# More products of zeros in TensorE's early gaps, and the second chunk's dbl moved ahead of the first sum

**Profiler page.** How to read it: one execution, slowest core, us unless ns; L and a number is a source line. 1 busy time by engine, 2 the same in 40 slices (tenths; PEclk the granted TensorE clock), 3 DMA queues, 4 the chain that set the end, 5 groups by cost and what they waited for, 6 DMA issues and landing times. The chain is left out here.

```text
span 179.4 us, 2627 instructions; the slowest of 8 cores (169.0 to 179.4 us)
## 1 busy us (share of the span) xinstructions
PE 140.5 (78%) x784; PEld 84.7 (47%) x784; DVE 132.8 (74%) x236; ACT 125.5 (70%) x289; POOL 132.0 (74%) x110
## 2 busy tenths in 40 slices
PE   6779998798984739978429949598849999897960
PEld 1438766446643415635215645165317357553840
DVE  4546481563765798986799974699998989977673
ACT  3555422419999856899859597965789767967662
POOL 2499941335967998999999999999999696750100
PEclk9999999755799765969975975579975599999997
DMA  5915481002899579503689200125400000000101
GB/s 72 291 38 136 109 204 61 0 11 74 219 228 224 122 220 236 167 7 64 155 227 239 55 0 5 56 75 129 114 0 0 0 4 5 25 5 0 44 2 44
DMA packets 10288, 16.43 MB, mean 92 GB/s; under 512 B 2593, under 2 KB 7458, under 8 KB 10274
## 3 DMA queue, kind: packets, MB, share of 16 engines
q1 hardware_dynamic: 10274, 16.27, 36.3%
HBM read 13.67 MB, written 2.59 MB: 91 GB/s over the span
## 5 line engine op out<-in xcount | busy, mean ns | idle before, releaser
L1339 DVE TENSOR_TENSOR_SCAN st<-dec,st 128x996 f32<-128x996 f32 (+2 forms) x40 | 73.7, 1859 | 13.5 <-ACT dec L978 12.8
L1175 POOL TENSOR_TENSOR yc<-st,bc_rep 128x992 f32<-128x992 f32 (+2 forms) x39 | 69.7, 1796 | 12.3 <-DVE st L1339 12.3
L978 ACT ACTIVATE dec<-dt_rep,head 128x248 f32<-128x248 f32 (+2 forms) x160 | 60.4, 420 | 10.7 <-DVE st L1339 10.6
L1154 POOL TENSOR_TENSOR st<-du_rep,bc_rep 128x992 f32<-128x992 f32 (+2 forms) x18 | 35.5, 1970 | 2.7 <-DMA bc_rep<-bc_rows 2.7
L637 PE MATMUL by_bank<-yc,mid 128*32 128x248 f32 (+2 forms) x320 | 27.2, 425 | 2.9 <-POOL yc L1175 2.4
L528 PE MATMUL bank<-ht,wcx 128*128 128x248 f32 (+1 forms) x64 | 20.4, 479 | 0.5 <-ACT dtv L946 0.5
L1322 DVE TENSOR_TENSOR st<-du_rep,by_bank 128x992 f32<-128x992 f32 (+2 forms) x18 | 17.8, 1009 | 3.8 <-PE by_bank L621 2.3
L528 PEld LDWEIGHTS bank<-ht,wcx 128*128 128x128 f32 x64 | 14.7, 258 | 7.3 <-issue 4.1
L637 PEld LDWEIGHTS by_bank<-yc,mid 128*32 128x32 f32 x320 | 7.7, 120 | 15.6 <-issue 7.7
L664 PE MATMUL bank<-head,x 128*128 128x128 f32 x8 | 2.2, 346 | 10.8 <-DVE x L1371 10.0
L682 PE MATMUL bank<-xm,tail 128*128 128x256 f32 (+3 forms) x18 | 8.3, 582 | 2.9 <-ACT u L911 2.3
(11 more groups left out here) (190 smaller groups left out, 254.7 us busy)
## 6 DMA issues: line engine op xcount, KB each, us to landing
dt_rep<-dt_rows SPq DMA_DIRECT2D x24, 124.0 KB, 3.3
du_rep<-du_rows SPq DMA_DIRECT2D x24, 124.0 KB, 3.5
bc_rep<-bc_rows SPq DMA_DIRECT2D x12, 186.0 KB, 4.2
tail<-in_tail SPq DMA_DIRECT2D x1, 800.0 KB, 5.3
dt_rows<-dtv SPq DMA_DIRECT2D x6, 124.0 KB, 2.9
du_rows<-duv SPq DMA_DIRECT2D x6, 124.0 KB, 1.9
bc_rep<-bc_rows SPq DMA_DIRECT2D x4, 156.0 KB, 3.1
taps_all<-in_convw SPq DMA_DIRECT2D x1, 512.0 KB, 6.3
```

Source lines behind the costliest of these rows:

```text
L978: last = activate(cols[:, j, 1:], times[:, j, :], ACT.Exp, scale=a_cols[:, J * k + j, n:n + 1])
L1154: tt(segments(s)[:, :, 1:], replicas(du_rep, c)[:, :, k, :], bc_of(c)[:, 0, n, :].unsqueeze(1).broadcast_to([P, J, CH[c]]), ALU.mult).then ...
L1175: tt(products_of(s), segments(s)[:, :, 1:], bc_of(c)[:, 1, n, :].unsqueeze(1).broadcast_to([P, J, CH[c]]), ALU.mult).then_inc(cmul_done, 1)
L1339: nc.vector.tensor_tensor_scan(states, dec[s % 2][:, 0:size], states, 0.0, ALU.mult, ALU.add).then_inc(scan_done, 1)
```

**Starting point.**

| | before |
|---|---|
| median of 3 runs | 181.38 us (181.35 to 181.99) |
| the profiled execution's own time | 181.37 us |
| span of the profiled core (core 1, the slowest) | 179.4 us |
| spans of the eight cores | 169.0 to 179.4 us |
| mean granted TensorE clock of the cores | 0.811 to 0.857 |
| busy on core 1: TensorE / VectorE / ScalarE / GpSimd | 140.5 / 132.8 / 125.5 / 132.0 us |
| products of zeros on core 1 at the line that issues them | 14 records, 6.7 us |

**Task.**

```python
h = layernorm(x) * norm_w + norm_b
xp, z = split(h @ in_proj_w.T)                 # 128 -> 256 + 256
u = silu(conv1d_causal(xp, conv_w, 4 taps) + conv_b)
dt, Bm, Cm = split(u @ x_proj_w.T)             # "dbl": 64 + 16 + 16
dt = softplus(dt @ dt_proj_w.T + dt_proj_b)
for t in range(1024):                          # state: 256 x 16
    state = exp(dt[t] * A) * state + (dt[t] * u[t]) * Bm[t]
    y[t] = sum_n(state * Cm[t])
x1 = layernorm(x + ((y + u * D) * silu(z)) @ out_proj_w.T + x)
# then: mix of 3 neighbours, 9 paths of 128 -> 32 -> 128, the path of the
# highest score kept for each token, two more layer norms
```

**Modification.** The numbers of zero products in the prologue go from 6, 1, 3, 1, 1 to 9, 2, 5, 3, 2 (ahead of the first transposes, the first x projections, the second transposes, dbl and dt), and one more now stands behind dt, ahead of the first replication: 22 in place of 12. `project_dbl(1)` is issued ahead of `sum_states(0)`. ScalarE's copy of the third group of transposes (c == 2) is issued two half steps later, behind the second chunk's softplus.

```diff
             pe.wait_ge(warm_ready, 1)
-            keep_busy(6)
+            keep_busy(9)
             pe.wait_ge(ones_ready, 1)
             pe.wait_ge(head_loaded, 16)
             transpose_tokens(0)
-            keep_busy(1)
+            keep_busy(2)
             project_first_x(0)
             project_first_x(1)
+            keep_busy(5)
+            transpose_tokens(1)
             keep_busy(3)
-            transpose_tokens(1)
+            project_dbl(0)
+            keep_busy(2)
+            project_first_dt()
             keep_busy(1)
-            project_dbl(0)
-            keep_busy(1)
-            project_first_dt()
             pe.wait_ge(selrep_ready, 1)
             pe.wait_ge(dt_ready, 1)
             replicate_first(dtv, dec[1])
@@
             for q in range(2 * STEPS):
                 s, odd = q // 2, q % 2
+                if q == before(1, "PROJ_DBL"):
+                    project_dbl(1)
                 if not odd and 0 <= s - SUM_LAG < UNITS:
                     sum_states(s - SUM_LAG)
@@
-                for c in range(1, NC):
+                for c in range(2, NC):
                     if q == before(c, "PROJ_DBL"):
                         project_dbl(c)
@@
-                    if 1 < c < len(TR_TILES) and q == before(c, "TR_ACT"):
+                    if 1 < c < len(TR_TILES) and q == before(c, "TR_ACT") + 2 * (c == 2):
                         copy_transposed(c)
```

**Outcome.** The edit saved 5.1% of the run time.

The changed kernel takes 172.66 us (median of 4 executions) against 181.54 us before, a ratio of 0.949 with a 95% interval of 0.943 to 0.955. Four more executions of the same kernel beside the last experiment gave 172.74 us and a ratio of 0.949 (0.947 to 0.951). The ratios leave out executions like the changed kernel's at 176.46 us, in which the four cores of one die showed a clock of 0.735 to 0.785 and the others 0.84 to 0.87.

A forecast was written before the change was run, and what follows sets the result against it. The prediction took the slowest core to bound the kernel, held back by TensorE's lower clock in the first 30 us. It summed 181.4 - 6.9 + 1 = 175.5 us, range 171.5 to 182.0.

The forecast's parts named there:

- The time is that of the slowest core: All cores, TensorE's first 30 us: equal work, spans 169.0 to 179.4 us, parted by clocks of 1.2 and 2.4 GHz.
- as core 3 did: Prologue: likelier, some core has a slow first replication and a fast rest, like core 3 at 172.5 us, 6.9 us less.
- The moved dbl: Second chunk's dbl on core 1: started at 33.28 us with input ready at 31.58; moving it saves up to 1.7 us.
- The late copy: Third transposes' copy, now behind the softplus: next convolution starts some 2.5 us later; 1 us added in the sum.
- The way to end slower: Prologue: one core stays at the lower clock to 30 us, zero products delay replication up to 1.7 us; 182.9 us, slower 0.14.

The follow-up runs named there:

- the last experiment: The changed kernel with ScalarE's copy of the third transposes back in its old place, ahead of the softplus: 173.36 us against 172.74 for the changed kernel beside it.

**Why the prediction was right, and where it was off.**

The forecast was 175.5 us (171.5 to 182.0), faster with a chance of 0.76; measured were 172.66 us. The direction and the main mechanism held; the size was 2.8 us short, and two terms of the sum were off.

- **The time is that of the slowest core, and the cores differ by TensorE's clock in the first 30 us.** Right. With the ten further zero products alone, the order left as it was, the kernel took 173.28 us against 181.25 and every core did its first replication in 1.30 us; with no zero products in the prologue and the new order kept, every core took 2.4 us and the kernel 177.79 us. This is the main cause of the outcome: the zero products bring all eight cores to the higher clock before the first replication, where two of eight were before, and they are worth 8.0 of the 8.9 us. The Trainium skill, in "TensorE: Matmul & The Clock Gate", Part 1, says "the default state is throttled, and activity releases the throttle"; the two counts, none of eight cores and eight of eight, agree.
- **Some core would still do its first replication slowly and the rest fast, as core 3 did, so 6.9 us would be won.** This step failed in its size. No core of the profiled execution did; the slowest went from 179.4 to 169.6 us, 9.8, and in two other executions to 170.6 and 170.7. What was not seen is that the core taken as the model had reached the higher clock and lost it just before (0.74 us for its first dbl, then 2.42 for its first replication), and that the products behind the second transposes work against this loss. With 1, 1 and 0 of them, as before, and all the others kept, five of eight cores fell back and the kernel took 177.22 us. With all of them in place a repetition of the changed kernel still had two cores that fell back, for about 3 us each, and took 172.19 us in that execution.
- **The moved dbl is worth up to 1.7 us (and nothing in the sum).** Probably too low for a slow core, too high for a good one. On a core whose clock rises at 30 us, the move ahead of the first sum brought it and dt into the short stretch at the higher clock: with the new order and no zero products they took 1.05 and 1.10 us there, against 1.73 and 2.02 before the change, and the span was 176.0 us against 179.4. On core 5, at the higher clock both before and after, the whole change gave 0.4 us, and with all zero products in place the new order took the kernel from 173.28 to 172.7 us. The order alone gave 178.35 us against 181.25, with ranges that overlap.
- **The late copy costs about 1 us.** The wait was there (TensorE idle 3.35 us, ScalarE 1.51 and up to 1.47 us), the cost in time was not: with the copy back in its old place the kernel took 173.36 us against 172.74, with overlapping ranges. ScalarE then waits 1.54 us for the transposes and starts the softplus 2.05 us later.
- **The way to end slower, a core that stays at the lower clock to 30 us and pays for the zero products as well.** It appeared in neither profiled execution of the changed kernel, and outside its one execution of 176.46 us no core took over 170.8 us. Its price, 182.9 us, also lay above the stated range. At the higher clock the three products behind the second transposes take 0.81 us together, and on core 1 they end 0.48 us before dbl has its input.

The 2.8 us that were missed come from two terms: about 1.8 from the 6.9, which by the medians should have been 8.7, and 1 from the copy, which cost about nothing. That the range was met owes nothing to errors that cancel, as both had the same sign.

**What to carry to other kernels.**

Where all cores do the same work and the time is the slowest core's, compare the same group of instructions across the cores before costing a change: the spread between them (169.0 to 179.4 us here) is about what lifting the slow ones can win (9.8 us), and durations show the clock where the record of it does not. Products of zeros in TensorE's gaps pay when a long stretch of TensorE work on the critical chain follows, and here they had to reach up to that stretch: raising the clock and then leaving gaps gave 177.2 us, filling those too 172.7. Here they paid only when they brought every core along: with the new order, none at all gave 177.8 us and the twelve of before 178.4. A projection that the next chunk waits for is better placed right behind the work that holds the clock up than behind a gap (1.05 us for 1.73 on a core whose clock rose late).

**What was not expected of the hardware.**

- Long f32 work could leave the clock low for a long time. In the kernel before, core 1 worked on f32 products without a gap from 14.67 to 30.05 us and its second half of the convolution, from 26.58 us on, still took 3.68 us. With few late zero products, core 3's TensorE was busy for 12.00 of 12 us (14 to 26 us into the span) at a granted clock of 0.50, and its second half of the convolution still took 3.66 us. In the whole change bf16 zero products and short f32 work from 1.2 us on had all eight cores at the higher clock by 10.5 us. It is not f32 as such: with no zero products at all, core 0's replication at 15.17 us took 2.42 us and its next one, at 18.36 us, 1.33. What makes the difference between these cores is not shown.
- The granted clock reads 1.00 at the start of every core, also while the nine zero products start 0.43 us apart, which is the lower clock. On core 1 of the kernel before it still read 1.00 at 28 to 30 us, beside a half of the convolution of 3.68 us; it agreed with the durations from its first fall to 0.50 on, at about 33.6 us. The Trainium skill says in "TensorE: Matmul & The Clock Gate", Seeing it yourself, that the trace's events of this clock have been observed to be unreliable on trn2; these rows agree.
- When a core's clock rises differs from one execution to the next, and nothing in these runs shows what decides it. The same kernel, before the change, gave 177.4 to 183.0 us in 14 executions, and the core at 179 to 181 us was now one, now another.
